# Five expert tiles woven into the last routing chain of a state-space layer with routed experts

**Trace summary.** The page is one execution under the profiler, slowest core; times in us unless marked ns, Lnnn a source line. Parts: engine busy times, 40 slices in busy tenths (PEclk is TensorE's granted clock), DMA queues, the critical chain, the costliest instruction groups (busy, mean ns, idle before and its releaser), DMA issues. The chain is left out here.

```text
span 364.9 us, 4470 instructions
## 1 busy us (share of the span) xinstructions
PE 227.8 (62%) x1030; PEld 115.3 (32%) x1030; DVE 294.9 (81%) x534; ACT 215.4 (59%) x490; POOL 240.3 (66%) x154
## 2 busy tenths in 40 slices
PE   3976485636957835796777326352416356999990
PEld 2412131102211412231143004120004345998980
DVE  1305699999999999999989999999993545687862
ACT  5677539887569875449976235632420425686871
POOL 0300659999999999599999779982890041243443
PEclk9995589555996565596665555655555559899996
DMA  6419880282391472291085166000003557689810
GB/s 164 117 46 226 199 227 7 41 223 84 120 200 35 116 202 83 78 209 34 10 183 163 58 142 177 0 0 1 7 22 117 210 148 234 193 247 297 265 55 8
DMA packets 26314, 45.13 MB, mean 124 GB/s; under 512 B 3607, under 2 KB 9989, under 8 KB 26288
## 3 DMA queue, kind: packets, MB, share of 16 engines
q1 hardware_dynamic: 24096, 41.89, 42.5%
q0 software_dynamic: 1472, 2.40, 2.2%
q10 hardware_dynamic: 720, 0.56, 0.6%
HBM read 24.61 MB, written 3.90 MB: 78 GB/s over the span
## 5 line engine op out<-in xcount | busy, mean ns | idle before, releaser
L1475 POOL TENSOR_TENSOR cs<-s_sb,c_rep 128x1024 f32<-128x1024 f32 x63 | 147.5, 2354 | 45.1 <-DVE s_sb L1141 44.8
L953 ACT ACTIVATE dA_ps<-delta_x,a_neg 128x512 f32<-128x512 f32 x128 | 86.1, 684 | 62.7 <-DVE s_sb L1141 57.4
L1141 DVE TENSOR_TENSOR_SCAN s_sb<-dA_ps,carry,dbu 128x512 f32<-128x512 f32 x64 | 77.2, 1262 | 0.1
L1141 DVE TENSOR_TENSOR_SCAN s_sb<-dA_ps,dbu 128x512 f32<-128x512 f32 x64 | 73.8, 1204 | 0.9 <-ACT dA_ps L953 0.3
L721 PE MATMUL y_ps<-cs,const_sb 128*32 128x512 f32 x256 | 52.8, 912 | 18.5 <-POOL cs L1475 9.8
L1117 DVE TENSOR_TENSOR dbu<-du_x,b_ps 128x1536 f32<-128x1536 f32 (+1 forms) x31 | 54.1, 1744 | 1.8 <-PE b_ps L703 1.8
L1514 POOL DMA_INDIRECT out<-late,cs x23 | 22.6, 983 | 40.4 <-DVE late L1363 40.1
L703 PE MATMUL b_ps<-bc_parts,selb 96*128 96x512 bf16 x32 | 16.0, 500 | 46.2 <-DVE dbu L1117 44.8
L1463 POOL TENSOR_TENSOR dbu<-du_x,b_rep 128x512 f32<-128x512 f32 x30 | 38.0, 1268 | 1.3 <-DMA b_rep<-bc_dram 0.7
L601 PE MATMUL m_ps<-hT,w_uk 128*128 128x512 f32 x64 | 34.3, 668 | 4.4 <-ACT res_raw L864 4.4
L1486 POOL DMA_INDIRECT xs_dram<-rows,pos x16 | 15.8, 987 | 24.9 <-DVE pos L1205 18.9
(11 more groups left out here) (176 smaller groups left out, 393.3 us busy)
## 6 DMA issues: line engine op xcount, KB each, us to landing
early<-in_w_pack SPq DMA_DIRECT2D x23, 515.0 KB, 4.6
delta_x<-early SPq DMA_DIRECT2D x32, 256.0 KB, 4.9
du_x<-early SPq DMA_DIRECT2D x32, 256.0 KB, 4.9
b_rep<-bc_dram SPq DMA_DIRECT2D x16, 256.0 KB, 3.1
c_rep<-bc_dram SPq DMA_DIRECT2D x16, 256.0 KB, 3.4
cs<-xs_dram SPq DMA_DIRECT2D x23, 65.0 KB, 3.4
x_sb<-in_x SPq DMA_DIRECT2D x4, 256.0 KB, 3.5
xs_dram<-zrow ACTq DMA_DIRECT2D x4, 130.0 KB, 3.8
```

The costliest lines, as they stand in the source:

```text
L953: A(dA_ps[:, G % DA_RING, :], delta_x[:, h, e, :], ACT.Exp, scale=a_neg[:, n:n + 1]).then_inc(s_dA_ready, 1)
L1141: V.tensor_tensor_scan(s_sb[:, G % S_RING, :], dA_ps[:, G % DA_RING, :], dbu[:, b % 2, e, :], init, ALU.mult, ALU.add).then_inc(s_scan_don ...
L1475: G_.tensor_tensor(cs[:, o:o + 2, :], s_sb[:, i:i + 2, :], c_rep[:, q, :].unsqueeze(1).to_broadcast([P, 2, T]), ALU.mult).then_inc(s_cs_po ...
```

**Timings so far.**

- median of 3 runs: 368.03 us (367.95 to 368.86)
- profiled execution, its own time: 366.7 us
- its span in the profile: 364.9 us
- busy PE / DVE / ACT / POOL: 62% / 81% / 59% / 66% of the span
- mean granted TensorE clock: 0.70
- last scan ends: 271.4 us
- gate of the last half chunk starts: 277.41 us
- positions of the last chunk written: 292.76 us
- last TensorE work ends: 356.65 us

**Computes.**

```python
h = x * rsqrt(mean(x * x) + eps) * norm_w
u, res = split(h @ in_w, 2)
u = silu(causal_conv4(u, conv_w) + conv_b)
dt, Bm, Cm = split(u @ x_proj_w, [64, 80])
delta = softplus(dt @ dt_w + dt_b)
s_t = exp(delta_t * A) * s_(t-1) + delta_t * u_t * B_t      # 256 x 16 states
y_t = sum_n(s_t * C_t) + u_t * D
x1 = layernorm(2 * x + (y * silu(res)) @ out_w)

aff = x1 @ centroids.T                                       # 8 experts
eid, alpha = argmax(aff), sigmoid(max(aff))
xln = layernorm(x1) * ln_g[eid] + ln_b[eid]
ffn = relu(xln @ w1[eid] + b1[eid]) @ w2[eid] + b2[eid]      # 128 -> 512 -> 128
out = layernorm(x1 + alpha * ffn)
```

**Modification.** The five known tiles are spread over the last routing chain in all four compute streams. Their rows get a place of their own in a buffer of the convolution stage, so SyncE loads them, and their weights, earlier. Zero rows behind each expert's tokens are filled once three chunks are counted, six times 128 rows per expert instead of two. VectorE takes the last two products with C, with C broadcast into PSUM by a matmul. SyncE loads four weights ahead of the first late rows. Some pieces of chunk 2's routing move by one to three scans, and the statistics of the late tiles have a new order.

```diff
+FILL = 6
...
-        STATS_AT = [NE - 2, NE - 2, NE - 1] + [NE + 2 * j for j in range(len(PAIRS) - PAIRS_E - 3)]
-        NORM_AT = STATS_AT[:3] + [k + 1 for k in STATS_AT[3:]]
+        STATS_AT = [NE - 1, NE - 1] + [NE + max(0, 2 * j - 5) for j in range(2, len(PAIRS) - PAIRS_E)]
+        NORM_AT = STATS_AT[:2] + [k + 1 for k in STATS_AT[2:]]
...
-            return c == NB * 2 - 1
+            return c >= NB * 2 - 2
...
+            sp.wait_ge(s_fill_ready, 1)
+            for k in (0, 4):
+                fill_rows(sp, registers(SP, fill_row, k, E * REGION - FILL * P))
             sp.wait_ge(s_early_ready, 2)
...
+            load_weights(0, expert_of[0])
+            load_weights(1, expert_of[1])
             sp.wait_ge(s_scattered, 16 * (NT - TT))
-            sp.wait_ge(s_ysum_done, NB)
+            sp.wait_ge(s_res_ready, NCH)
             for k in range(NE):
                 load_rows(k, row_of[k])
+            for k in range(2, NE):
                 load_weights(k, expert_of[k])
-
-            sp.wait_ge(s_fill_ready, 1)
-            fill_rows(sp, registers(SP, fill_row, 0, E * REGION - 2 * P))
 
             sp.wait_ge(s_slots_ready, 2)
             expert_of = registers(SP, et, 0, E - 1)
             row_of = [registers(SP, row0, k, E * REGION - P) for k in (0, 4)]
-            load_weights(NE, expert_of[0])
-            sp.wait_ge(s_filled, 16 * E)
+            for i in range(4):
+                load_weights(NE + i, expert_of[i])
             sp.wait_ge(s_last_scattered, 16 * TT)
             for i in range(ROWS_AHEAD):
                 load_rows(NE + i, row_of[i // 4][i % 4])
-                if i == 2 or i == 4:
-                    load_weights(NE + i // 2, expert_of[i // 2])
...
+            def c_fill():
+
+                pe.wait_ge(s_dbu_dve, n_dbu_dve(NB))
+                mm(b_ps[:], selb[:, NQ, :], bc_parts[:, buf(NCH - 1), :], start=True, stop=True).then_inc(s_c_ps, 1)
...
+            last = NCH - 1
+            state_sum(NB - 2)
+            state_sum(NB - 1)
             ffn_T(0)
+            out_fill(last)
+            ffn_up(0)
             ffn_T(1)
-            for k in range(NS + 1):
+            ffn_up(1)
+            ffn_down(0)
+            ffn_T(2)
+            x1T_fill(last)
+            ffn_up(2)
+            aff_fill(last)
+            ffn_down(1)
+            ffn_T(3)
+            rank_fill(last)
+            count_fill()
+            ffn_up(3)
+            ffn_down(2)
+            ffn_T(4)
+            ffn_up(4)
+            ffn_down(3)
+            ffn_down(4)
+            ffn_T(NE)
+            ffn_T(NE + 1)
+            for k in range(NE, NS + 1):
...
-            x_twice(NCH - 1)
-            rstd_of(NCH - 1)
-            normed(NCH - 1)
-            x1T_copy(NCH - 1)
+            last = NCH - 1
             for m in range(PAIRS_E):
                 in_rstd(m)
-            alpha_exp(NCH - 1)
-            act.wait_ge(s_fill_ready, 1)
-            fill_rows(act, registers(mybir.EngineType.Activation, fill_row, 4, E * REGION - 2 * P))
             xsT_affine(0)
+            rstd_of(last)
+            relu(0)
+            normed(last)
             xsT_affine(1)
-            for k in range(NS):
+            relu(1)
+            xsT_affine(2)
+            x1T_copy(last)
+            relu(2)
+            alpha_exp(last)
...
+                V.tensor_tensor(cs[:, o:o + 2, :], s_sb[:, i:i + 2, :], b_ps[:].unsqueeze(1).to_broadcast([P, 2, T]),
                                 ALU.mult).then_inc(s_cs_dve, 1)
...
-            stats(NCH - 1)
-            shift(NCH - 1)
+            last = NCH - 1
             for m in range(PAIRS_E):
                 in_stats(m)
-            for k in range(NE):
+            dve.wait_ge(s_cs_pool, n_cs_pool(2 * NB))
+            in_norm(0)
+            in_norm(1)
+            gate(NCH * H - 1)
+            for k in range(2, NE):
                 in_norm(k)
-            route_tokens(NCH - 1)
-            make_alpha(NCH - 1)
-            rank_tokens(NCH - 1)
+            stats(last)
+            shift(last)
+            relu_last(0)
+            relu_last(1)
+            out_z(0)
+            relu_last(2)
+            route_tokens(last)
+            make_alpha(last)
+            rank_tokens(last)
+            out_z(1)
...
+            relu_last(3)
+            out_z(2)
             routed(V.scalar_tensor_tensor(out=jump[:, 0:E - 1], in0=taken[:, 1:E], scalar=float(P), in1=jump[:, 0:E - 1],
...
-            pieces_last = [(5, -1, send_rows)]
+            pieces_last = [(4, -1, send_rows)]
...
+            pool.wait_ge(s_filled, 16 * E)
             send_rows(NCH - 1)
```

More of the change, by code:

```diff
@@ L105, in fused_mamba_routed_ffn @@
         ident = sb("ident", [P, P])
-        selb = sb("selb", [PARTS * 2 * D_STATE, NQ, P], BF16)
+        selb = sb("selb", [PARTS * 2 * D_STATE, NQ + 1, P], BF16)
         neg_i = sb("neg_i", [2 * 2 * D_STATE, 2 * D_STATE], BF16)
@@ L127, in fused_mamba_routed_ffn @@
         zeros = sb("zeros", [P, 8])
-        zrow = sb("zrow", [P, 2, ROW])
+        zrow = sb("zrow", [P, FILL, ROW])
         w_in = sb("w_in", [P, 2 * D_INNER])
@@ L148, in fused_mamba_routed_ffn @@
         x_sb = sb("x_sb", [P, NT, D_MODEL])
-        junk = sb("junk", [P, TT, P])
         ss = sb("ss", [P, NT])
@@ L152, in fused_mamba_routed_ffn @@
         rms = sb("rms", [P, NT])
-        h_sb = sb("h_sb", [P, TT, P])
-        hT = sb("hT", [P, D_CONV - 1 + T])
+        n_hT, n_h = D_CONV - 1 + T, TT * P
+        conv_sb = sb("conv", [P, max(n_hT + H * T + 2 * n_h, NS * ROW)])
+        hT = conv_sb[:, 0:n_hT]
+        res_raw = conv_sb[:, n_hT:n_hT + H * T].rearrange("p (h t) -> p h t", h=H)
+        h_sb = conv_sb[:, n_hT + H * T:n_hT + H * T + n_h].rearrange("p (j d) -> p j d", j=TT)
+        junk = conv_sb[:, n_hT + H * T + n_h:n_hT + H * T + 2 * n_h].rearrange("p (j d) -> p j d", j=TT)
         late = sb("late", [P, 2, 2, H, T])
         u_sb, yg = late[:, 0, :, :, :], late[:, 1, :, :, :]
-        res_raw = sb("res_raw", [P, H, T])
         res_sb = sb("res_sb", [P, 2, H, T])
@@ L239, in fused_mamba_routed_ffn @@
         flat = lambda t: t.rearrange("p a b c -> p (a b c)")
-        xs = cs[:].rearrange("p a t -> p (a t)")[:, 0:NS * ROW].rearrange("p (k d) -> p k d", d=ROW)
+        xs = conv_sb[:, 0:NS * ROW].rearrange("p (k d) -> p k d", d=ROW)
         wp = early_sb[:, 0:W_RING * W_ROW].rearrange("p (k f) -> p k f", f=W_ROW)
@@ L270, in fused_mamba_routed_ffn @@
         s_y_clear = sem("y_clear")
+        s_c_ps = sem("c_ps_filled")
         s_y_du = sem("y_du")
@@ L398, in fill_rows @@
             for row in rows_of_fill:
-                eng.dma_start(xs_dram[bass.ds(row, 2 * P), :].rearrange("(p a) d -> p a d", a=2), zrow[:]).then_inc(s_filled, 16)
+                eng.dma_start(xs_dram[bass.ds(row, FILL * P), :].rearrange("(p a) d -> p a d", a=FILL), zrow[:]).then_inc(s_filled, 16)
         def n_on_dve(b):
@@ L431, in dt_of, with xsT_of @@
             return dA_ps[:, 0, :] if g == 0 and h == 1 else m_ps[:, h, :]
+        def xsT_of(k):
+            return b_ps[:, 0:P] if k < NE else m_ps[:, k % 2, 0:P]
         def h_last(k):
-            return (y_ps[:] if k % 2 else dA_ps[:, 2, :])[:, 0:P]
+            return (dA_ps[:, 2, :] if k < NE or k % 2 == 0 else y_ps[:])[:, 0:P]
         def y_e(k):
-            return (b_ps[:] if k % 2 else dA_ps[:, 3, :])[:, 0:P]
+            return (dA_ps[:, 3, :] if k < NE or k % 2 == 0 else b_ps[:])[:, 0:P]
         @block.sync
@@ L449, in _ @@
             sp.dma_start(w_dt[:], dt_w).then_inc(s_dt_in, 16)
-            sp.dma_start(cs[0:PARTS * 2 * D_STATE, 0, :], selb_c).then_inc(s_selb_in, 16)
+            sp.dma_start(cs[0:PARTS * 2 * D_STATE, 0:2, :].rearrange("p a t -> p (a t)")[:, 0:(NQ + 1) * P], selb_c).then_inc(s_selb_in, 16)
             sp.wait_ge(s_taps_in, 16)
@@ L531, in _ @@
             expert_of = [e for k in range(0, NE, 4) for e in registers(SP, et_e, k, E - 1)]
+            for e in range(NE4):
+                sp.wait_ge(s_dl_in[1][e], 16 * NCH)
+                sp.wait_ge(s_dx_in[1][e], 16 * NCH)
+            load_weights(0, expert_of[0])
+            load_weights(1, expert_of[1])
             sp.wait_ge(s_scattered, 16 * (NT - TT))
-            sp.wait_ge(s_ysum_done, NB)
+            sp.wait_ge(s_res_ready, NCH)
             for k in range(NE):
                 load_rows(k, row_of[k])
+            for k in range(2, NE):
                 load_weights(k, expert_of[k])
-            sp.wait_ge(s_fill_ready, 1)
-            fill_rows(sp, registers(SP, fill_row, 0, E * REGION - 2 * P))
             sp.wait_ge(s_slots_ready, 2)
@@ L548, in _ @@
                 load_rows(NE + i, row_of[i // 4][i % 4])
-                if i == 2 or i == 4:
-                    load_weights(NE + i // 2, expert_of[i // 2])
             row_of = row_of[1]
-            for i in range(3, NL):
+            for i in range(4, NL):
                 if i % 4 == 0:
@@ L555, in _ @@
                 load_weights(NE + i, expert_of[i % 4])
```

(105 more changed lines are left out.)

**Effect.** The kernel now needs 0.87% more time.

The changed kernel takes 370.99 us (median of 5 runs, 370.62 to 372.61) against 368.03 us: a ratio of 1.0087, 95% interval [1.006, 1.0114]. It is slower.

What follows compares the result with a forecast made beforehand. It took one chain as the bound, from last gate through routing, scatter and reload to TensorE's tiles: 368.0 + 4 (positions) + 3 (loading) - 3.5 (tail) = about 371.5 us, slower (0.68), range 366.5 to 377.

Steps and rivals of the forecast that it cites:

- Tile 1 between the normed rows and their transposes costs 3 to 5 us: ScalarE's tile 1 rescale, then TensorE's up 1, down 0, transpose 2 precede the last chunk's affinity transposes: about 3 to 5 us.
- Up 2 ahead of the affinities costs 0.5 to 1.5 us: On TensorE, tile 2's six up matmuls stand before the last chunk's affinity matmuls: 0.5 to 1.5 us more.
- A higher clock through the woven work: Woven work lifts TensorE's clock, insertions under 3 us, rows land once issued: about 366.5 us; faster 0.2, within 0.3% 0.12.
- The C products on VectorE and an earlier gate give back about 1 us: Before the last chunk's positions, two VectorE products with C read from PSUM and an earlier gate save about 1 us.
- Positions roughly 4 us later: At the end of the last routing chain, the last chunk's scatter places come roughly 4 us later.
- About 3 us more in loading, slots included: From positions to late rows: slots about 1.5 us later, rows behind weights another 3, partly returned; about 3 us net.
- the wait behind the weights: In late-tile loading, four weight loads (2 MB) stand ahead of the first rows: another 3 us.
- what was to return half of it or more: In late-tile loading, freed fill issue and the earlier first norm return half or more of the 3 us row delay.
- 3 to 4 us less at the end: In the tail, one up product, two down products and a bubble disappear: 3 to 4 us saved.

**Why the prediction was right, and which terms were off.**

The forecast was 371.5 us, slower; 370.99 us was measured. The main cause is two delays that stand one behind the other on the path to the first late row. First, work of the early tiles was put between the normed rows of the last chunk and its positions: these places, to which its rows are scattered, were known 3.4 us later (296.14 instead of 292.76 us). Second, the slots (expert and first row of each late tile) were written behind more tile work and the late rows queued behind 2 MB of weights: from positions to the first late transpose it took 20.6 us instead of 17.5, and TensorE stood still for 13.7 us. The saving at the end was 2.6 us, less than the 6.5 us lost. With the rows put ahead of three of the weights the kernel took 0.9981 times the time before (interval 0.9959 to 1.0003), with the routing chain put ahead of the tiles 0.9964 (0.9932 to 0.9995), where the changed kernel took 1.0087.

The two gains did not add up (both edits: 0.9948, 0.9913 to 0.9982), and the traces say why. With both delays gone the early tiles themselves, one finished before the next began, held VectorE until 311.25 us, though the late rows had been issued at 300.3. With these tiles pipelined as well the kernel took 0.9848 (0.9819 to 0.9876). All four kernels keep the early loads, the early zero rows and the two products with C on VectorE; what each of these is worth alone was not tried.

Term by term:

- *Tile 1 between the normed rows and their transposes costs 3 to 5 us.* It was 4.0: the transposes followed the normed rows by 0.05 us before and by 4.03 after. Right.
- *Up 2 ahead of the affinities costs 0.5 to 1.5 us.* It cost nothing: from the transposes to the affinity matmuls it took 1.80 us before and 1.75 after. TensorE, which had more work in this stretch, was granted 0.90 of its clock from 290 to 295 us (0.50 before), so up 2 fitted beside ScalarE's copy of the transposes, and the affinity matmuls took 0.96 us instead of 1.87. A higher clock through the woven work had been named as the way to a better time; it gave back about 1 us, not enough.
- *The C products on VectorE and an earlier gate give back about 1 us.* This step failed. A product on VectorE did fall from 3.85 to 1.22 us, but the last scan ended 3.1 us later, and the gate came 0.4 us later. One product now stands ahead of the last two scans (1.22 us), a tiny operation of the routing, moved by a scan, grew from 0.14 to 1.25 us beside a GpSimd product, and about 0.9 us was there since the first chunk (its first wide product of delta, u and B at 45.82 instead of 44.90 us). Where the last comes from was not tried.
- *Positions roughly 4 us later.* 3.4, in part by errors that cancel. Beside the terms above, ScalarE's relu of tile 0 held the normed rows for 0.5 us, which the forecast had not named. VectorE's copy of the affinities, on the other hand, began 0.03 us behind the last affinity matmul instead of 0.57 us: before, the norms of the early rows stood ahead of it, and their last load had landed only at 288.03 us. So the early loads gave back 0.5 us, which it had not named either.
- *About 3 us more in loading, slots included.* 3.1: the slots came 5.1 us behind the positions instead of 3.6 (forecast: 1.5 more), the rows were issued 2.1 us behind the first weights instead of 0.7 and used 7.4 us behind their issue instead of 3.0. SyncE, which had no fills to issue any more, took 1.6 us less from the slots to the weights, and the first norm no longer waited for a second pair of rows, 2.7 us less. The net is right, but partly by luck: the wait behind the weights, put at 3 us, cost 5.9 (1.5 and 4.4), and what was to return half of it or more returned 4.2 (1.6 and 2.7). Before, the rows were not issued until the scatter of the last chunk had landed; in the kernel after, the chain of waits no longer goes through the scatter but through slots, register reads and weights. The chain of waits of the kernel before (start, us, what):

```profile
296.96 5.61 DMA xs_dram<-rows,pos
```

- *3 to 4 us less at the end.* 2.6: from the first late transpose to TensorE's last work 43.8 us instead of 46.4. The term left out that the pipeline of tiles now starts empty: ScalarE's statistics of the second pair stood ahead of the first rescale, and TensorE stood idle for 1.05 us behind its first transposes.

Together 3.4 + 3.1 - 2.6 = 3.9 us, which is the difference of the two spans (368.8 and 364.9). The medians differ by 3.0, since the profiled execution of the kernel before was 1.3 us faster than its median. That the forecast came within 1 us of the time is therefore partly luck; that work put into the chain and loads put ahead of the rows would cost more than the tail saves is what the runs bear out.

On the queue of loads the Trainium skill has a rule that fits: "DMA: Bandwidth & Descriptors", section "Queues, rings and completion order", says that each DMA engine takes the descriptors of a ring in their order. The traces agree: rows of 65 KB behind four loads of 515 KB were used after 7.4 us, behind one after 3.0 and 3.6.

**What to carry to other kernels.**

Work woven into a chain of waits is free only where it fits into a gap of its engine: place it by what the next link of the chain waits for, on every engine, since here one rescale on ScalarE drew a whole tile in front of the transposes. Before moving work out of a wait into such a chain, look whether the wait ends any earlier; if it does not, the work was free where it was. And in one queue of loads the small ones that start the next stage go ahead of the large ones that it needs later.

**What the runs showed of the hardware.**

In these traces a VectorE operation with both inputs in SBUF waits for a GpSimd product beside it, even where it is tiny. The timeline of the kernel after, a GpSimd product and a VectorE operation on 128 x 4 values:

```profile
232.63 1.26 POOL L1533 TENSOR_TENSOR dbu<-du_x,b_rep 128x512 f32<-128x512 f32 x1
232.66 1.25 DVE L1228 SCALAR_TENSOR_TENSOR nmr<-mv,rstd 128x4 f32<-128x4 f32 x1
```

Both end at 233.9; before, where it ended between two GpSimd operations, the same operation took 0.14 us. With one input in PSUM it doesn't wait. The product of 128 x 1024 states with C took 3.85 us from SBUF, beside a GpSimd product that ended at 274.17. The two lines of the kernel before:

```profile
232.79 0.14 DVE L1176 SCALAR_TENSOR_TENSOR nmr<-mv,rstd 128x4 f32<-128x4 f32 x1
...
271.43 3.85 DVE L1149 TENSOR_TENSOR cs<-s_sb,c_rep 128x1024 f32<-128x1024 f32 x1
```

With C in PSUM, in the kernel after, it took 1.22 us, also beside a GpSimd product:

```profile
267.88 4.67 POOL L1545 TENSOR_TENSOR cs<-s_sb,c_rep 128x1024 f32<-128x1024 f32 x2
...
270.86 1.22 DVE L1201 TENSOR_TENSOR cs<-s_sb,b_ps 128x1024 f32<-128x1024 f32 x1
```

The Trainium skill, "SBUF — State Buffer", section "SBUF: two separate sides", states this as an exclusive lock on a shared pair of ports, which a VectorE operation with two SBUF inputs needs against a GpSimd operation that reads SBUF; the first of them keeps it for its whole length. The rows agree.

SyncE took 4.2 us from the slots (301.23) to the first weight load (305.44), in which it reads 12 values into registers: about 0.35 us each. These reads lie on the path to the first late row in the changed kernel and in the one with the rows put ahead of three of the weights. In the kernel before, the path goes through the landing of the last scatter instead, and in the two kernels with both delays gone through the early tiles.
